# Attention operands in 64-row halves with 32-row tails

## The diff under test

The 72 rows of nine part products become 64 rows of eight, with an even and an odd head of the quad stacked in rows 0 to 63 and 64 to 127. The ninth product (third part times third part) and the three shift rows go into 32-row tails, `q_tail` and `k_tail`, one 32-row group for each of the four heads. A score is now a 64-row matmul and a 32-row tail that adds to the same PSUM bank. The maxima contract over the 64 rows, so they leave the ninth product out; `place` orders them so that consecutive pieces take heads in opposite halves, and the first two pieces of a unit are issued together after the first pair of scores. A quad now takes 40 stack loads and 12 shift loads (18 and 3 before).

```diff
-PAIRS = 9
-KM = 96
-
-KX = P
+PARTS = 3
+KM = 64
+KR = 32
...
-        q_stack = sb("q_stack", [KX, RING, QUAD, L], BF16)
-        k_stack = sb("k_stack", [KX, RING, QUAD, L], BF16)
+        q_stack = sb("q_stack", [P, RING, QUAD // 2, L], BF16)
+        k_stack = sb("k_stack", [P, RING, QUAD // 2, L], BF16)
+        q_tail = sb("q_tail", [P, RING, L], BF16)
+        k_tail = sb("k_tail", [P, RING, L], BF16)
...
+        def place(n):
+
+            return n // (2 * QT * NB) * 2 + n % 2, n // (2 * NB) % QT, n // 2 % NB
...
-        STACKED = 16 * 2 * PAIRS
+        SHIFTED = 16 * QUAD * PARTS
+        STACKED = 16 * 2 * (2 * (PARTS * PARTS - 1) + QUAD)
...
-                    for t, stack in enumerate((q_stack, k_stack)):
-                        for x in range(3):
-                            for y in range(3):
-                                r = (x * 3 + y) * HD
-                                src = scratch[i, t, x if t == 0 else y].rearrange("(h d) t -> d h t", d=HD)
-                                sp.dma_start(stack[r:r + HD, i % RING], src).then_inc(stack_in, 16)
+                    for t, (stack, tail) in enumerate(((q_stack, q_tail), (k_stack, k_tail))):
+                        for x in range(PARTS):
+                            for y in range(PARTS):
+                                rows = scratch[i, t, x if t == 0 else y]
+                                if x * y == (PARTS - 1) ** 2:
+                                    for h in range(QUAD):
+                                        sp.dma_start(tail[h * KR:h * KR + HD, i % RING], rows[h * HD:(h + 1) * HD]).then_inc(stack_in, 16)
+                                    continue
+                                for par in range(2):
+                                    r = par * KM + (x * PARTS + y) * HD
+                                    src = rows.rearrange("(n par d) t -> par d n t", par=2, d=HD)[par]
+                                    sp.dma_start(stack[r:r + HD, i % RING], src).then_inc(stack_in, 16)
...
-                    for x in range(3):
-                        sp.dma_start(q_stack[KM + x:KM + x + 1, i % RING].rearrange("r h (q p) -> r (h q) p", p=P),
-                                     m_parts[:, x, :]).then_inc(shift_in, 16)
+                    for h in range(QUAD):
+                        for x in range(PARTS):
+                            r = h * KR + HD + x
+                            sp.dma_start(q_tail[r:r + 1, i % RING].rearrange("r (q p) -> r q p", p=P),
+                                         m_parts[h * QT:(h + 1) * QT, x, :]).then_inc(shift_in, 16)
...
-                    nc.gpsimd.memset(q_stack[64:KX, i].bitcast(F32), 0.0).then_inc(ring_set, 1)
-                    pool.wait_ge(ring_set, i * SET + 1)
-                    nc.gpsimd.memset(k_stack[64:KM, i].bitcast(F32), 0.0).then_inc(ring_set, 1)
-                    pool.wait_ge(ring_set, i * SET + 2)
-                    nc.gpsimd.memset(k_stack[KM:KX, i], -1.0).then_inc(ring_set, 1)
+                    nc.gpsimd.memset(q_tail[:, i].bitcast(F32), 0.0).then_inc(ring_set, 1)
+                    nc.gpsimd.memset(k_tail[:, i], -1.0).then_inc(ring_set, 1)
...
-                    h, q, half = n // (QT * NB), n // NB % QT, n % NB
-                    s = i % RING
-                    nc.tensor.matmul(next_slot(), q_stack[0:KM, s, h, q * P:(q + 1) * P],
-                                     k_stack[0:KM, s, h, half * HB:(half + 1) * HB],
+                    h, q, half = place(n)
+                    s, r = i % RING, slice(h % 2 * KM, (h % 2 + 1) * KM)
+                    nc.tensor.matmul(next_slot(), q_stack[r, s, h // 2, q * P:(q + 1) * P],
+                                     k_stack[r, s, h // 2, half * HB:(half + 1) * HB],
                                      start=True, stop=True).then_inc(slot_filled, 1)
...
-                        h = pair * 2 + g
+                        r = slice(g * KM, (g + 1) * KM)
+                        nc.tensor.matmul(psS[:, pair, g * HB:(g + 1) * HB],
+                                         k_stack[r, s, pair, kt * P:(kt + 1) * P],
+                                         q_stack[r, s, pair, half * HB:(half + 1) * HB],
+                                         start=True, stop=False)
+                    for g in range(2):
+                        r = slice((pair * 2 + g) * KR, (pair * 2 + g + 1) * KR)
                         last = nc.tensor.matmul(psS[:, pair, g * HB:(g + 1) * HB],
-                                                k_stack[:, s, h, kt * P:(kt + 1) * P],
-                                                q_stack[:, s, h, half * HB:(half + 1) * HB],
-                                                start=True, stop=True)
+                                                k_tail[r, s, kt * P:(kt + 1) * P],
+                                                q_tail[r, s, half * HB:(half + 1) * HB],
+                                                start=False, stop=True)
                     last.then_inc(score_done, 1)
...
-                        if more:
-                            piece(ahead_i, first + pair)
+                        if more and pair == 0:
+                            piece(ahead_i, first)
+                            piece(ahead_i, first + 1)
...
-                        nc.vector.reduce_max(mpiece[:, i % 2, n:n + 1], next_slot(), AX).then_inc(slot_emptied, 1)
+                        h, q, half = place(n)
+                        col = (h * QT + q) * NB + half
+                        nc.vector.reduce_max(mpiece[:, i % 2, col:col + 1], next_slot(), AX).then_inc(slot_emptied, 1)
```

More of the change, by code:

```diff
@@ L732, in attention @@
         CONST = 3 + QUAD
-        SET = 3
+        SET = 2
         EARLY = (0, 0, 0, 16)
-        STACKED = 16 * 2 * PAIRS
+        SHIFTED = 16 * QUAD * PARTS
+        STACKED = 16 * 2 * (2 * (PARTS * PARTS - 1) + QUAD)
         with nc.Block() as block:
@@ L781, in _ @@
                     load_shift(i)
-                sp.wait_ge(shift_in, NQUAD * 48)
+                sp.wait_ge(shift_in, NQUAD * SHIFTED)
                 sp.wait_ge(expert_load, 16 * len(expert_loads))
@@ L932, in unit @@
                     if u + 1 == UNITS and i + 1 < NQUAD:
-                        pe.wait_ge(shift_in, (i + 2) * 48)
+                        pe.wait_ge(shift_in, (i + 2) * SHIFTED)
                     for pair in range(2):
@@ L964, in _ @@
                     piece(1, n)
-                pe.wait_ge(shift_in, 48)
+                pe.wait_ge(shift_in, SHIFTED)
                 for pair in range(2):
```

## What the kernel has to compute

```python
def _attention(x, wq, wk, wv, wo, num_heads=16):
    B, S, H = x.shape          # 4, 1024, 128
    D = H // num_heads         # 8
    q = (x @ wq.T).reshape(B, S, num_heads, D)
    k = (x @ wk.T).reshape(B, S, num_heads, D)
    v = (x @ wv.T).reshape(B, S, num_heads, D)
    scale = 1.0 / jnp.sqrt(jnp.float32(D)).astype(x.dtype)
    scores = jnp.einsum('bqhd,bkhd->bhqk', q, k) * scale
    probs = jax.nn.softmax(scores, axis=-1)
    out = jnp.einsum('bhqk,bkhd->bqhd', probs, v).reshape(B, S, H)
    return out @ wo.T
```

## Baseline

| | before |
|---|---|
| median of 3 runs | 2077.59 us (2077.54 to 2078.14) |
| profiled execution, own time | 2078.79 us |
| profiled execution, span | 2076.8 us |
| TensorE matmul busy | 1717.4 us (83% of the span) |
| VectorE busy | 1611.7 us (78%) |
| ScalarE busy | 955.2 us (46%) |
| GpSimd busy | 578.2 us (28%) |
| mean granted TensorE clock | 0.896 |

### Its profile

The page is one execution under the profiler, slowest core; times in us unless marked ns, Lnnn a source line. Parts: engine busy times, 40 slices in busy tenths (PEclk is TensorE's granted clock), DMA queues, the critical chain, the costliest instruction groups (busy, mean ns, idle before and its releaser), DMA issues. The chain is left out here.

```text
span 2076.8 us, 20334 instructions
## 1 busy us (share of the span) xinstructions
PE 1717.4 (83%) x7297; PEld 727.9 (35%) x7376; DVE 1611.7 (78%) x2051; ACT 955.2 (46%) x1126; POOL 578.2 (28%) x239
## 2 busy tenths in 40 slices
PE   4587676678666655699999999999999889999997
PEld 2232332233232232123333333333333365555554
DVE  1999999999999946688888888888886245555555
ACT  3555346435433212056666666666667612222221
POOL 1555867858768934400000000000000000000000
PEclk9697798788887875589999999999999979999998
DMA  2000000000000003151111111111100000000000
GB/s 59 0 0 0 0 0 0 0 0 0 1 0 0 0 34 79 59 108 25 24 32 35 25 27 24 24 24 24 24 2 1 1 0 5 5 5 5 5 5 10
DMA packets 28671, 35.21 MB, mean 17 GB/s; under 512 B 6824, under 2 KB 14768, under 8 KB 28592
## 3 DMA queue, kind: packets, MB, share of 16 engines
q1 hardware_dynamic: 28592, 34.17, 7.8%
HBM read 25.37 MB, written 8.39 MB: 16 GB/s over the span
## 5 line engine op out<-in xcount | busy, mean ns | idle before, releaser
L1059 DVE TENSOR_REDUCE mpiece<-banks 128x1 f32<-128x512 f32 x1024 | 642.1, 683 | 89.9 <-PE banks L875 83.8
L999 ACT ACTIVATE probs<-psS 128x1024 f32<-128x1024 f32 x512 | 496.2, 1021 | 274.3 <-PE psS L891 257.9
L327 POOL TENSOR_TENSOR state<-state,cbc 128x1024 f32<-128x1024 f32 x128 | 396.7, 3113 | 182.7 <-DVE state L640 181.2
L640 DVE TENSOR_TENSOR_SCAN state<-dA,dBu 128x1024 f32<-128x1024 f32 x128 | 405.1, 3165 | 4.4
L875 PE MATMUL banks<-k_stack,q_stack 96*128 96x512 bf16 x1024 | 371.7, 401 | 22.0 <-DVE mpiece L1059 21.2
L891 PE MATMUL psS<-q_stack,k_stack 128*128 128x512 bf16 x945 | 288.5, 381 | 5.0 <-ACT probs L999 0.8
L417 PE MATMUL psY<-state,ident 128*128 128x512 f32 x512 | 275.1, 686 | 19.9 <-DVE xx L588 13.3
L901 PE MATMUL banks<-probs,vq 128*32 128x512 f32 x2048 | 273.3, 605 | 0.0
L1353 ACT ACTIVATE gate<-psA 128x512 f32<-128x512 f32 x128 | 76.4, 598 | 284.1 <-PE psU L1323 284.1
L1387 DVE TENSOR_TENSOR hT<-gate,psU 128x512 f32<-128x512 f32 x128 | 87.3, 687 | 141.3 <-ACT gate L1353 141.3
L833 POOL COPY vq<-v_all 128x256 f32<-128x256 f32 x16 | 6.4, 402 | 683.7 <-PE banks L901 683.7
(11 more groups left out here) (171 smaller groups left out, 1441.3 us busy)
## 6 DMA issues: line engine op xcount, KB each, us to landing
q_stack<-scratch SPq DMA_DIRECT2D x144, 64.0 KB
k_stack<-scratch SPq DMA_DIRECT2D x144, 64.0 KB
scratch<-probs SPq DMA_DIRECT2D x24, 256.0 KB
out<-xs SPq DMA_DIRECT2D x8, 256.0 KB, 2.3
w<-in_w1T SPq DMA_DIRECT2D x1, 1024.0 KB, 13.8
w<-in_w3T SPq DMA_DIRECT2D x1, 1024.0 KB, 16.5
q_stack<-m_parts SPq DMA_DIRECT2D x48, 8.0 KB, 1.8
xs<-in_x SPq DMA_DIRECT2D x1, 512.0 KB
```

What stands on the lines that cost most here:

```text
L327: nc.gpsimd.tensor_tensor(state[:, j % STATES, :], state[:, j % STATES, :], cbc[:, n % 2, :], ALU.mult).then_inc(hc_ready, 1)
L640: nc.vector.tensor_tensor_scan(state[:, j % STATES, :], dA[:, j % SLOTS, :], dBu[:, h, :], 0.0, ALU.mult, ALU.add).then_inc(scans, 1)
L999: nc.scalar.activation(probs[:, u % 2, pair, :], psS[:, pair, :], ACT.Exp, scale=SCALE).then_inc(exp_done, 1)
L1059: nc.vector.reduce_max(mpiece[:, i % 2, n:n + 1], next_slot(), AX).then_inc(slot_emptied, 1)
```

## A guess before measuring

TensorE was taken to bound the attention loop: per unit 0.44 us less for pieces, 0.3 more for shape changes, net 0.14, counted as 0.12; 235 x 0.12 = 28 us less, giving 2050 us, range 1995 to 2125.

## Measured

Change in run time: +4.6%.

| | before | after |
|---|---|---|
| median | 2077.86 us (4 runs, 2077.54 to 2079.26) | 2173.07 us (4 runs, 2170.99 to 2181.2) |
| ratio | | 1.0464, 95% interval 1.0435 to 1.0493: slower |
| span of the profiled execution | 2076.8 us | 2173.1 us |
| TensorE matmul busy | 1717.4 us | 1790.1 us |
| first to last start of the exponentials | 895.2 to 1636.5, 741.3 us | 891.8 to 1732.8, 841.0 us |

The attention loop, measured by its exponentials, is 99.7 us longer and starts 3.4 us earlier; that is the whole difference of the spans, 96.3 us.

The account below looks back on a forecast made before the run.

Parts of the forecast that it names:

- two 64-row matmuls run side by side: Attention loop, TensorE: matmuls in separate 64-row array halves overlap, so four maxima pieces cost two slots, 0.44 us less per unit.
- The strongest case on the other side: Attention loop: row halves do not overlap, adding 0.88 and 0.3 us to 256 units, about 2370 us; slower overall 0.34.
- a change of array shape costs 0.1 us: TensorE in each unit: shape changes estimated at 0.1 us, rising from two to five, about 0.3 us more.
- The prediction's milder bad case: Attention loop: shape changes of 0.2 us cost 0.16 us a unit net, about 2115 us; slower overall 0.34.
- TensorE's unit would be 2.70 us: Attention loop: one unit takes 0.14 us less on TensorE, 2.70 us, with VectorE's 2.48 us below it.
- pieces in pairs would lose only 0.02 us to the three banks: Attention loop units: paired pieces wait for the three banks, so 0.12 us of gain was counted instead of 0.14.
- The rival, that the changes of shape themselves are the loss: Attention loop, set against the bank wait in follow-ups: shape changes cause the loss; shorter reductions leave 3.02 us; no chance given.
- the loads stay off the path: Each quad's loads: 40 stack loads instead of 18 move nearly the same bytes off the path; no time was charged.
- the loop would stay at full clock: Attention loop, TensorE: seen at full clock from 1060 to 1600 us before; no cost for a slower clock was counted.
- 28 us of gain: Attention loop: pieces run in about 235 of 256 units, each 0.12 us shorter, 28 us in all; faster 0.58.

## Afterwards

### Why the prediction was wrong

The change made the kernel 4.64% slower (2173.07 us against 2077.86); the prediction was 2050 us, range 1995 to 2125, with 0.58 on faster. The attention loop goes through 16 quads (four heads of one batch element) of 16 units (512 queries x 128 keys); from the first to the last start of its exponentials it grew by 99.7 us, from 741.3 to 841.0. The cause has two parts. In most units the second of two pieces waits about 0.31 us for a PSUM bank that VectorE is still reading, and TensorE, which works in program order, holds everything behind it. And at the end of every quad TensorE waits for the row maxima (the shift), which now come in 12 loads instead of three, and behind 8 of these 15 waits it runs at half clock for 3 to 24 us. Putting three loads back takes 48.0 us off the loop; shortening VectorE's reductions to a quarter of each piece as well takes off another 68.1 us and ends 16.4 us below the loop before (99.7 = 48.0 + 68.1 - 16.4).

- **That two 64-row matmuls run side by side: right.** In the trace after, two of them together last 0.39 us, as long as one; two 96-row ones before took 0.60 us. The strongest case on the other side, no overlap and about 2370 us, did not come about (its own terms, 0.88 and 0.3 us for 256 units, add up to about 2380).

- **That a change of array shape costs 0.1 us, and that there are five in a unit: right.** Pairs start 0.22 us apart within a shape and 0.31 to 0.32 us apart across a change. The Trainium skill, "TensorEngine Tiling (Array Packing)", section Tiling Modes, says that changing the tiling mode drains the engine. The trace agrees in that each change costs time, 0.10 us here. The prediction's milder bad case, 0.2 us a change and 2115 us, is not what happened either.

- **That TensorE's unit would be 2.70 us: right as far as TensorE goes.** With the same matmuls in the same order, and VectorE reducing only 128 of 512 columns, the unit measured 2.71 us.

- **That pieces in pairs would lose only 0.02 us to the three banks: wrong, and the step on which the sign turned.** The prediction took 0.12 us a unit as the gain instead of 0.14 on that account, and no row stood behind the 0.02. The wait measured 0.31 us, and the unit became 3.02 us, 0.18 longer than the 2.84 before, instead of 0.12 shorter. VectorE's total of 2.48 us a unit, below TensorE's 2.70, said that VectorE had time on average; it did not say when its banks come free. The three banks hold one pair and a half: the second pair comes 0.85 us after the first one, and the bank of the first pair's first piece, which the second pair's second piece needs, comes free only 1.17 us after that first piece started. VectorE's idle time in a unit grew from 0.35 to 0.54 us while it was the engine being waited for. The Trainium skill, "TensorEngine Tiling (Array Packing)", section Performance Considerations, warns that tiling speeds up TensorE but not the emptying of PSUM; the trace bears this out with those 0.31 us.

- **The rival, that the changes of shape themselves are the loss, falls.** With the tails contracted over 64 rows, three of the five changes disappear (0.3 us), yet the unit fell only to 2.91 us: the second piece still waited for its bank. With the first two pieces moved behind the second pair of scores, one change is added, and the unit fell to 2.82 us.

- **That the loads stay off the path: wrong for the small ones.** The prediction spoke of the 40 stack loads, and TensorE shows no wait for those in the loop; it gave the 12 shift loads no price. They are issued one by one, 8.05 us for 12 against 1.78 us for three. The three left room: issued from 1408.75 to 1410.53 us, for scores that began at 1415.28. The 12 start 7 us before the next quad's first scores could begin (1413.29 against about 1420.4) and hold them back by 1.88 us there, 29.8 us over the loop. With three loads and nothing else changed the kernel took 2126.3 us instead of 2173.07.

- **That the loop would stay at full clock: assumed, and wrong behind these waits.** After a wait of 3.49 us TensorE ran at the half level, 1.2 GHz, for about 24 us, and over the loop for about 50; with three loads it ran at full clock behind the loop's start (1.00 from 904 to 1686 us). What the three loads gave beyond the waits themselves, 18.2 us, is put down to this; it is a difference, and the 50 us at the half level come to about the same (some 22 us, an estimate from units of 4.03 and 2.28 us).

- **The two parts hide each other.** Moving the first two pieces of a unit behind its scores, alone, shortened the unit by 0.20 us and left the kernel at 2174.5 us: the shift waits rose to 38.2 us and the clock fell. With the three loads as well it took 2095.9 us, within 0.8% of before.

With the bank wait taken out by the shorter reductions and with three loads, the loop came 16.4 us below the one before, where the prediction had 28 us of gain. The kernel before was not run with shorter reductions, but its TensorE was busy 198.68 of 200 us in the loop, so they could have given it little. So the gain that the arithmetic of TensorE promised exists, a little smaller, but the change as it stands does not reach it. What is missing from 16.4 to 28 us lies in units with extra work: a unit with the token product, two in each quad, also pays for more changes of shape (3.83 us, before 3.65), and the 21 units without pieces gain nothing from stacked pieces and pay 0.2 us each for the changes.

### What to carry to other kernels

When matmuls are packed so that two run at once, write down the cycle of the buffers they fill, not only the sums per engine: here, with three banks and an engine that empties one in 0.6 us, the second of a pair waited for the first of the pair before it, and TensorE, working in order, made all the work behind it wait as well. A layout that needs more small transfers has to be priced by how long they take to issue, from the moment their data are ready to the moment of use (12 loads 8.05 us, three 1.78). And when an edit shortens a unit but not the kernel, look at the next deadline: here the time went straight into another wait, so that only both edits together showed what each was worth.

### What the runs showed of the hardware that was not expected

A wait of a few microseconds cost more than its length. After 3.49 us of standing still the clock came back at half, and though TensorE was then busy almost without a gap, it stayed there for 24 us. Window of the kernel after, then the timeline of TensorE where the clock rose:

```profile
1684.00:1708.00 24.00, 23.43 (x94) 5.18 (x94) 0.55 (x2) 11.09 (x12) 0.00 (x0) 0.51 0.00 1
```

```profile
1706.55 0.61 PE L902 MATMUL psS<-q_stack,k_stack 64*128 64x512 bf16 x2
...
1708.55 1.07 PE L918 MATMUL banks<-probs,vq 128*32 128x512 f32 x8
1709.55 0.39 PE L902 MATMUL psS<-q_stack,k_stack 64*128 64x512 bf16 x2
```

The eight value products took 1.94 us at the half level and 1.07 at full clock, the unit 4.03 us (1688.59 to 1692.62) and 2.29 (1709.55 to 1711.84). After the wait of 1.88 us that ended at 1422.43 the matmuls were at full clock at once and stayed there; after another of 1.88 us, which ended at 1051.23, they began at full clock and ran at the half level from about 1053 to 1056.6. What decides when the clock falls and rises was not tried.

The other thing is how exactly two row halves overlap: a 64-row piece and a 64-row score of the other half, written to different banks, also start together (1412.26 and 1412.27 in the rows of the unit with the transposed maxima), though they belong to different products.
